# Expert stage: the second batch's last norm one pair of chunks later, GpSimd's weight splits behind the norms, and the scaling of loaded expert weights behind the next statistics

### What does this kernel compute?

```python
x = x + _L0_attn_ref(_layernorm(x), ...)                 # A
x = x + _L0_xattn_ref(ctx_1024, _layernorm(x), ...)      # X
x = x + _L0_ffn_ref(_layernorm(x), ...)                  # F
x = x + _L1_attn_ref(_layernorm(x), ...)                 # D
x = x + _L1_xattn_ref(_layernorm(x), ctx_1024, ...)      # E
x = x + _L1_ffn_ref(_layernorm(x), ...)                  # M

# F: one main unit and two experts that the mean token of a batch picks
main = gelu(x @ W1m + b1m) @ W2m + b2m
top_vals, top_idx = top_k(softmax(mean(x, axis=1) @ w_gate + b_gate), 2)
h = gelu(einsum('bnd,bkdh->bknh', x, W1e[top_idx]) + b1e[top_idx])
eo = einsum('bknh,bkhd->bknd', h, W2e[top_idx]) + b2e[top_idx]
return a * main + (1 - a) * einsum('bk,bknd->bnd', gate_w, eo)

# M: all eight experts are computed, two of them are used by each token
lang_probs = softmax(x @ lang_w.T + lang_b)
router_probs = softmax(x @ router_w.T + router_b + 0.1 * expert_weights(lang_probs))
top_p, top_i = top_k(router_probs, 2)
h = gelu(einsum('bsd,edh->bseh', x, w1) + b1)            # 8 experts, 512 hidden
expert_out = einsum('bseh,ehd->bsed', h, w2) + b2
```

### Which lines change?

Three lists change. The second batch's transposes of the last norm go from pair 22 to 24, and its router from pair 24 to 26, so that router and the exponential of the language logits stand behind the same pair. GpSimd's splits of the second weights stand at other pairs, each now waits until the output chunks ahead of its pair are done (`y_mm`), and the ones at pairs 4 and 24 also wait until VectorE has finished the norm E or M of the second batch (`ln_hat`). On VectorE the scaling of an expert's loaded weights is an item of its own, `F_scale`; for the second batch's first expert it goes behind the first batch's residual add and the statistics of its next norm.

```diff
--- before.py
+++ after.py
@@ -90,12 +90,13 @@
     0: [("X_values", 1), ("stats", "X", 1)], 1: [("hat", "X", 1)], 2: [("turnx", "X", 1)], 3: [("split", "X", 1), ("tokens", 1)],
     4: [("keys", "X", 1)], 5: [("limits",)], 6: [("E_kv",)], 7: [("X_bias",)], 13: [("F_main",)],
     8: [("x_add", "X", 0)], 9: [("stats", "F", 0)], 10: [("hat", "F", 0)], 11: [("turnx", "F", 0)],
-    12: [("split", "F", 0), ("F_gate", 0)], 14: [("F_split", 0, 0)], 15: [("F_split", 0, 1), ("F_bias", 0)]}
+    12: [("split", "F", 0), ("F_gate", 0)], 14: [("F_split", 0, 0), ("F_scale", 0, 0)],
+    15: [("F_split", 0, 1), ("F_scale", 0, 1), ("F_bias", 0)]}
 X_FILL = [[("hidden", 0)], [("hidden", 1)], [("chunk", 0)], [("chunk", 1)], [("chunk", 2)]]
 F_ITEMS = [
     ("x_add", "X", 1), ("stats", "F", 1), ("chunk", 3), ("hat", "F", 1), ("chunk", 4), ("chunk", 5),
     ("turnx", "F", 1), ("chunk", 6), ("split", "F", 1), ("F_gate", 1), *chunks(7, 10), ("F_split", 1, 0),
-    *chunks(10, 12), ("F_out", 0), ("stats", "D", 0), *chunks(12, 14), ("hat", "D", 0), ("F_split", 1, 1),
+    *chunks(10, 12), ("F_out", 0), ("stats", "D", 0), ("F_scale", 1, 0), *chunks(12, 14), ("hat", "D", 0), ("F_split", 1, 1), ("F_scale", 1, 1),
     ("chunk", 14), ("turnx", "D", 0), ("chunk", 15), ("F_bias", 1), ("split", "D", 0), ("chunk", 16), ("keys", "D", 0),
     ("chunk", 17), ("values", 0), ("queries", 16), ("chunk", 18), ("chunk", 19), ("queries", 17), ("chunk", 20), ("chunk", 21),
     ("scores", 16, 0), ("chunk", 22), ("scores", 16, 1), ("chunk", 23), ("scores", 16, 2), ("scores", 16, 3)]
@@ -111,9 +112,10 @@
 
 M_PAIRS = range(2, B * NE * NM, 2)
 M_CHAIN_ITEMS = late_chain(1)
-M_AT = [2, *range(6, 20, 2), 18, *range(20, 30, 2), 32, 34]
+M_AT = [2, *range(6, 20, 2), 18, 20, 24, 26, 26, 28, 32, 34]
 M_LATE = {n: [item for at, items in zip(M_AT, M_CHAIN_ITEMS[1:]) if at == n for item in items] for n in M_AT}
-W2_AT = [4, 8, 12, 22, 26, 36, 38, 42]
+W2_AT = [4, 8, 12, 16, 24, 26, 30, 36]
+W2_AFTER = {4: ("E", 1), 24: ("M", 1)}
 Y_OUT = {B * NE * NM - 4: [("y_out",)]}
 M_ITEMS = [("x_add", "D", 1), *M_CHAIN_ITEMS[0], *late_d[15]]
 for n in M_PAIRS:
@@ -585,6 +587,9 @@
             def m_pair(n):
 
                 if n in W2_AT:
+                    if n in W2_AFTER:
+                        pool.wait_ge(ln_hat, ln_index(*W2_AFTER[n]) + 1)
+                    pool.wait_ge(y_mm, F_CHUNKS + n)
                     w2_split(W2_AT.index(n))
                 e = n // NM - 1 - NE
                 if n % NM or not 1 <= e <= NE - 2:
@@ -1004,7 +1009,7 @@
                 v.max_index(f_idx[:, b], f_max[:, b], f_lg[:, b]).then_inc(f_idx_s, 1)
                 v.tensor_scalar(f_nmax[:, b:b + 1], f_max[:, b, 0:1], -1.0, None, ALU.mult).then_inc(f_nmax_s, 1)
 
-            def f_split(b, k):
+            def f_scale(b, k):
                 if k == 0:
                     dve.wait_ge(f_exp, b + 1)
                     v.reciprocal(f_ers[:, b:b + 1], f_es[:, b:b + 1]).then_inc(f_pick, 1)
@@ -1206,7 +1211,7 @@
                 v.tensor_copy(pT[k][:, lo:S], bank[D_T[k % 2]][:, lo:S]).then_inc(pT_dve, 1)
 
             do = {"stats": ln_stats_of, "hat": ln_hat_of, "split": split_z, "keys": keys, "tokens": tokens, "x_add": x_add,
-                  "values": values_of, "F_gate": f_gate, "F_split": f_split, "F_out": f_out, "E_s": e_s_piece,
+                  "values": values_of, "F_gate": f_gate, "F_scale": f_scale, "F_out": f_out, "E_s": e_s_piece,
                   "E_o": e_o_piece, "E_ln": e_ln_piece, "M_router": m_router, "M_lang": m_lang, "M_best": m_best, "M_b2": m_b2}
```

### Where does the old version spend its time?

One profiled execution on the slowest core, in us unless ns is written; L12 is line 12 of the kernel. 1 busy time (PEld: TensorE's weight loads), 2 busy tenths in 40 slices (PEclk: granted clock), 3 DMA queues, 4 the chain that ended last, 5 costly groups with the idle time before them and its releaser, 6 DMA issues.

```text
span 504.6 us, 8863 instructions
## 1 busy us (share of the span) xinstructions
PE 487.3 (97%) x3021; PEld 407.7 (81%) x3021; DVE 347.1 (69%) x905; ACT 293.7 (58%) x617; POOL 186.3 (37%) x249
## 2 busy tenths in 40 slices
PE   7999999999999999999999999999999999699997
PEld 3888888989888888788887777787777888587785
DVE  5577867776788786733736776785787623858997
ACT  2446676655666666556455564556557456277673
POOL 4244333333543336511534655543320241610421
PEclk9999999999999999999999999999999999899999
DMA  7900000000000030002600011000000000003100
GB/s 216 315 29 1 3 0 2 1 1 1 1 0 2 2 90 6 1 1 78 186 0 22 22 43 44 0 2 1 2 0 2 2 0 1 1 0 116 54 21 22
DMA packets 18769, 16.28 MB, mean 32 GB/s; under 512 B 3067, under 2 KB 14621, under 8 KB 18725
## 3 DMA queue, kind: packets, MB, share of 16 engines
q1 hardware_dynamic: 18725, 15.71, 10.8%
HBM read 15.17 MB, written 0.54 MB: 31 GB/s over the span
## 4 chain that ended last, share of the span: by engine, by line
PE 76%; DVE 11%; ACT 5%; issue 3%; DMA 2%; POOL 1%; SPq 1%; ACTq 0%; DVEq 0%
PE psum L1467 65%; PE psum L1652 6%; PE psum L1698 3%; DVE pT_lo L1198 3%; DMA consts<-consts_dram 1%; ACT pT_hi L853 1%; DVE xhat L959 1%; DVE neg_max L1175 1%; ACT h_full L736 1%; PE psum L1478 1%; SPq L400 1%; DMA F_b2e<-F_b2e_dram 1%; ACT probs L844 1%; DVE bn L948 1%; DVE h_lo L1369 0%
## 5 line engine op out<-in xcount | busy, mean ns | idle before, releaser
L844 ACT ACTIVATE probs<-psum,neg_max 128x592 f32<-128x592 f32 (+4 forms) x128 | 82.2, 642 | 84.7 <-DVE neg_max L1175 84.4
L1175 DVE TENSOR_REDUCE neg_max<-psum 128x1 f32<-128x592 f32 (+4 forms) x128 | 80.0, 626 | 37.0 <-PE psum L1467 36.5
L536 POOL TENSOR_SCALAR probs<-probs,rdenom 128x589 f32<-128x589 f32 x64 | 48.8, 762 | 93.7 <-DVE rdenom L1192 93.7
L1467 PE MATMUL psum<-k_hi,q_hi 128*128 128x296 f32 (+1 forms) x192 | 70.5, 367 | 2.0 <-ACT probs L844 1.6
L1198 DVE TENSOR_TENSOR pT_lo<-psum,pT_hi 128x512 fp32r<-128x512 f32 (+1 forms) x80 | 53.1, 681 | 26.0 <-ACT pT_hi L853 25.6
L736 ACT ACTIVATE h_full<-psum,M_b 128x512 f32<-128x512 f32 x64 | 43.6, 688 | 32.2 <-PE psum L1467 27.2
L1467 PE MATMUL psum<-k_hi,q_lo 128*128 128x296 f32 (+1 forms) x192 | 58.9, 307 | 0.0
L1467 PE MATMUL psum<-k_lo,q_hi 128*128 128x296 f32 (+1 forms) x192 | 58.7, 305 | 0.0
L1467 PE MATMUL psum<-z_hi,w_hi 128*128 128x512 f32 x120 | 55.4, 462 | 0.9 <-ACT h_full L736 0.4
L853 ACT CAST pT_hi<-psum 128x512 fp32r<-128x512 f32 (+1 forms) x80 | 45.1, 585 | 9.5 <-PE psum L1652 9.5
L1467 PE MATMUL psum<-z_lo,w_hi 128*128 128x512 f32 x120 | 47.8, 398 | 0.0
(11 more groups left out here) (265 smaller groups left out, 1067.5 us busy)
## 6 DMA issues: line engine op xcount, KB each, us to landing
M_w<-M_w_dram SPq DMA_DIRECT2D x8, 256.0 KB, 2.6
g_bc<-g_rows SPq DMA_DIRECT2D x8, 256.0 KB, 3.2
F_W1e<-F_W1e_dram SPq DMA_DIRECT2D x4, 256.0 KB, 2.7
F_W2e<-F_W2e_dram SPq DMA_DIRECT2D x4, 256.0 KB, 3.0
x<-x_dram SPq DMA_DIRECT2D x2, 256.0 KB, 3.0
X_WqT<-X_WqT_dram SPq DMA_DIRECT2D x1, 512.0 KB, 7.6
X_WkT<-X_WkvT_dram SPq DMA_DIRECT2D x1, 512.0 KB, 9.1
X_WvT<-X_WkvT_dram SPq DMA_DIRECT2D x1, 512.0 KB, 5.3
```

Source lines behind the costliest of these rows:

```text
L536: g.tensor_scalar(probs[hd.p][:, i, 0:S + C], probs[hd.p][:, i, 0:S + C], rdenom[:, hd.p, i:i + 1], 1.0, ALU.mult, ALU.mult).then_inc(prob ...
L844: a.activation(dst, src, ACT.Exp, bias=neg_max[:, hd.p, i:i + 1], accum_out=sums[:, hd.p, i:i + 1]).then_inc(exp_done, 1)
L1175: v.tensor_reduce(neg_max[:, hd.p, i:i + 1], scores, axes, ALU.max, negate=True).then_inc(max_ready, 1)
L1467: return nc.tensor.matmul(out, lhsT, rhs, start=start, stop=stop, skip_group_check=True)
```

### How fast was the old version?

| | before |
|---|---|
| median of 3 runs | 505.77 us (505.54 to 506.51) |
| the profiled execution: its time | 506.38 us |
| the profiled execution: its span | 504.6 us |
| TensorE matmuls busy | 487.3 us, 97% |
| VectorE busy | 347.1 us, 69% |
| ScalarE busy | 293.7 us, 58% |
| GpSimd busy | 186.3 us, 37% |
| TensorE idle for VectorE's xhat (L959) | 6.0 us in 3 waits, the longest 4.1 us |

### Did it help?

Change in run time: -1.5%.

The changed kernel takes 498.64 us (median of 4 runs, 498.36 to 498.99) against 506.14 us (505.54 to 506.92) for the kernel before beside it: 7.5 us less, ratio 0.9851 with a 95% interval of 0.9834 to 0.9868. The profiled execution took 498.36 us.

The account below looks back on a forecast made before the run. TensorE, busy 97% of the span, was taken to bound the kernel. Hole 4.1 + slow matmuls 1.3 + transposes 0.3 + middle 0.4 - loss 0.8 = 5.3 us, from 505.8 to 500.4 us, range 499.3 to 502.2.

Parts of the forecast that it names:

- the main cause: Second batch's last norm: TensorE's 4.12 us wait for xhat, slowed beside GpSimd's splits, would go whole; counted 4.1 us.
- The two cures: Last norm: fifth split waits, so xhat ends near 433.8, not 437.4; transposes stand one pair (about 3.2 us) later.
- The clock: Behind the last norm's hole: about 1.3 us of slow matmuls and 0.3 us in the transposes would go.
- The loss set against it: Router one pair nearer the gates, seventh and eighth splits colliding with VectorE's chain and halves: 0.8 us lost.
- the eighth split: At pair 36 it would collide with VectorE's work; part of the 0.8 us loss, no size of its own.
- The middle: First batch's residual add and norm about 0.7 us earlier, covering the transposes' 0.59 us wait; counted 0.4 us.

### Why was the prediction wrong in size?

**The direction and the main cause were right.** The prediction said that a hole in TensorE's stream at the second batch's last norm, made by GpSimd's expert splits slowing VectorE's xhat, would close. It did. With the moved and held-back splits alone, xhat takes 1.12 us instead of 4.73, the transposes wait 0.51 us instead of 4.12, and the stretch around them (from the copy of block E's turned probabilities to that of the turned gates) is 5.18 us shorter. That is the main cause of the measured 7.5 us. The whole change gains 5.55 us in this stretch.

**The two cures overlap, as it said.** With the later transposes and router alone the hole shrinks to 0.97 us although xhat still takes 4.76 us, and the stretch gains 3.30 us; 5.18 and 3.30 together give 5.55, not 8.5. The moved splits are the better cure, since the later router without them meets a split on GpSimd: its subtraction took 1.25 us instead of 0.17, and TensorE's waits for the gelus rose from 0.27 to 1.43 us, of which 0.58 us stays with the whole change (0.59 us) and 0.85 us does not.

**The clock was right, too.** The prediction counted 1.3 us for matmuls at the lower clock behind the hole and 0.3 us for slow transposes. With the splits alone 5.18 - 3.61 = 1.57 us are left beside the hole itself, and TensorE's work from the transposes to the router's matmuls took 3.67 us instead of 5.25. The granted clock was 0.50 from 438 to 440, right behind the hole of 4.12 us, and stayed at 1.00 behind one of 0.97 us.

**The loss set against it was too high.** The prediction took off 0.8 us for the router a pair later and for new collisions of the seventh and eighth split with VectorE. In the changed kernel one wait for a gelu grew from 0.27 to 0.59 us, the only one of this stretch that did, and the seventh split slowed one short instruction of the router (0.68 us instead of 0.17), for which TensorE did not wait. The stretch gained 5.55 us where the sum had 5.7 - 0.8 = 4.9, if the whole loss is put here; the eighth split's part of it belongs to the stretch behind.

**The step that failed is the eighth split.** The prediction held that moving GpSimd's eighth split from behind pair 42 to pair 36 would be one more collision, a part of that loss. It was a gain of 1.15 us. In the kernel before, the split followed directly on GpSimd's first sum of the column stage (the second batch's expert chunks, in which VectorE halves the hidden values for TensorE): 4.1 us of GpSimd in a row, in a stage in which VectorE had been busy for 3.58 of the 4 us from 464 on. VectorE's two subtractions beside the split took 3.10 us instead of 1.29, and TensorE waited 0.72 us for one of them. The cast ahead of them took 1.55 us instead of 0.43, but that is the sum's doing, and it takes 1.54 us with the whole change too. With the split put back alone in the changed kernel, TensorE's wait came back (0.73 us) and the stretch from the copy of the turned gates to the sixth sum of the column stage was 39.81 us long, as before; with the change it is 38.66. The prediction counted the collision at the new place and left out the one at the old place that went away. At the new place VectorE is busy for 6.04 of the 8 us from 450 on, with gaps of up to 0.92 us, its cast beside the split takes 0.54 us instead of 0.43, and TensorE does not wait. Whether it is VectorE's slack there that makes the split harmless, or that it no longer follows on a sum, no run tells apart.

**The middle was undersized.** The prediction said that the first batch's residual add would come earlier once VectorE no longer waited for loaded weights, and counted 0.4 us. The stretch there, from the second batch's gate maximum to the copy of E's turned probabilities, gained 0.71 us with the whole change and 0.67 us with the scaling alone. Timed, the scaling alone gained 1.5 us (ratio 0.9972, 0.996 to 0.9984), and 1.0 us among the runs that did not have the lowest mean clock (0.992). With the scaling in its old place this stretch also moved with the landing of the load: in three traces VectorE's wait for it was 4.70, 4.80 and 5.69 us, and the stretch 186.69, 186.75 and 187.70 us. The prediction left this out; how much of the timed gain it explains stays open.

**Added up:** 5.55 + 1.15 + 0.71 = 7.4 us against a predicted 5.3 and a measured 7.5. The two traces differ by 8.0 us; the 0.65 us beyond the sum lies ahead of everything that the change touches, so that 7.4 and 7.5 agree this closely is in part luck. The prediction's own sum gives 500.5 us and not the 500.4 it states, which changes nothing.

**How the slowing works.** In the kernel before, each of xhat's four pieces took 1.05 to 1.42 us beside the splits, about as long as one of GpSimd's instructions (1.04 and 1.26 us), and about 0.3 us without them. The Trainium skill says in "SBUF — State Buffer", section "Who interferes with whom", that VectorE and GpSimd share a pair of SBUF ports, that whoever issues first has it for a whole instruction while the other is fully blocked, and that VectorE instructions in a two-port mode or with two SBUF inputs are those that need it. The traces agree: a subtraction of 16 elements with both inputs in SBUF took 1.25 us beside a split instead of 0.17, while the add at 454.01 in the changed kernel, with one input from PSUM, took its usual 0.69 us although a split of 1.53 us was running. That xhat itself ran in a two-port mode is not shown by a trace; that the splits slow it is.

### What carries over to other kernels?

Place GpSimd's movable work by what VectorE is doing at that moment: behind a norm that TensorE is about to need, and in a stretch where VectorE has gaps, not next to other GpSimd work where VectorE is nearly full. Here, moving the splits and holding them back with semaphore waits until VectorE was done gave back 5.2 us at the norm, and TensorE waited for none of them. When a hole in TensorE's stream is closed, count the matmuls behind it too, if they ran at the lower clock, and look at every moved piece as a possible gain as well as a possible collision.

### What did the runs show that was not expected?

What a collision cost did not follow the length of VectorE's instruction. A subtraction of 0.17 us and a cast of 0.43 us each grew by 1.1 us beside GpSimd, and an xhat piece of about 0.3 us by 0.8 to 1.1 us. Where GpSimd's instruction was nearly over, it cost little: in the changed kernel the cast at 455.63, with 0.25 us of a split left, grew by 0.11 us. Small instructions of a serial chain, such as the router's, are thus hit hardest, in proportion.

GpSimd is slowed as well, but less: the first half of a split took 1.04 us where VectorE lost, and 1.53 us at 452.98, where VectorE's subtraction had started 0.06 us ahead of it.
